# Giving up the five extra pairs of edge groups that pass 4 builds as matrices

## What was changed

The five extra pairs are gathered in pass 4 like the others, and everything that built them goes: their codes, fills, copies, uses and sums, their columns in the small constant tiles, and one small load at the start. The ten stored pairs stay as they are.

```diff
-X_EVERY, X_FIRST, X_N = 20, 21, 5
-X_PAIRS = range(X_FIRST, PAIRS, X_EVERY)
...
-L_PAIRS = [G_PAIRS, [h for h in G_PAIRS if h not in X_PAIRS]]
+L_PAIRS = [G_PAIRS, G_PAIRS]
...
-            act.dma_start(by_pair(staging_x), in_extra(dst[0:1, :]).rearrange("o d s -> (o d) s").partition_broadcast(P)
-                          ).then_inc(s_idx, 16)
...
-                if p == 3 and h == PAIRS // 2:
-                    built_setup(dve, in_extra, [x[:, 0:X_COLS] for x in d_tmp], x_first, x_lo, x_codes, x_w)
...
-                if p == 4:
-                    if h - 1 in X_AT:
-                        extra_take(dve, X_AT[h - 1])
-                    if h - 2 in X_AT:
-                        extra_sum(dve, X_AT[h - 2])
-                    if h in X_AT:
-                        extra_codes(dve, X_AT[h])
-                    if X_AT.get(h + 1, 1) % RANGES == 0:
-                        extra_lo(dve, X_AT[h + 1] // RANGES)
...
-                if p == 4 and h in X_AT:
-                    extra_fill(pe, X_AT[h], 0)
-                if h in D_PAIRS or p == 4 and h in X_PAIRS:
-                    if h in D_PAIRS:
-                        pe.wait_ge(a_taken, sums_taken(p, unit))
-                    else:
-                        pe.wait_ge(x_summed, X_PAIRS.index(h) * 2 + 2)
+                if h in D_PAIRS:
+                    pe.wait_ge(a_taken, sums_taken(p, unit))
...
-                if p == 4 and h in X_AT:
-                    extra_fill(pe, X_AT[h], 2)
-                if p == 4 and h - 1 in X_AT:
-                    extra_use(pe, X_AT[h - 1])
```

More of the change, by code:

```diff
@@ L99 @@
 AGG_AT = {next(g for g in range(GROUPS + SLOTS) if g % SLOTS == SLOTS - 1 and g > LIMIT[k]): k for k in range(BLKS)}
-X_EVERY, X_FIRST, X_N = 20, 21, 5
-X_PAIRS = range(X_FIRST, PAIRS, X_EVERY)
-X_COLS = len(X_PAIRS) * PU
-X_UNITS = len(X_PAIRS) * 2 * RANGES
-X_AT = {X_EVERY * (k // (2 * RANGES)) + k % (2 * RANGES) * X_EVERY // (2 * RANGES): k for k in range(X_UNITS)}
-L_PAIRS = [G_PAIRS, [h for h in G_PAIRS if h not in X_PAIRS]]
+L_PAIRS = [G_PAIRS, G_PAIRS]
 SLOW_RING = 1
@@ L168, in gnn @@
         base = sb("base", [P, GROUPS])
-        basei = sb("basei", [1, PAIRS + D_COLS + X_COLS], I32)
+        basei = sb("basei", [1, GROUPS + BASES], I32)
         ident = sb("ident", [P, P])
@@ L265, in gnn @@
         h1 = acc[:, 2, 0:NP].rearrange("p (t f) -> p t f", f=F)
[L266 to L269, removed]
+        D_BANK = 3
         y_sum = view(9824, BT, F)
[L271 to L279, removed]
         staging_f = view(11280, D_COLS).bitcast(I32)
@@ L359, in gnn @@
         raw_ready, act_counts, dve_counts = sems("raw_ready", A_SLOTS), sem("act_counts"), sem("dve_counts")
-        x_taken, x_used, x_summed = (sem(f"x_{x}") for x in ("taken", "used", "summed"))
         s_mean = sem("s_mean")
@@ L550, in start_dve_votes @@
             done(dve, dve.tensor_scalar(iota_h[:, TILES:], iota_h[:, 0:936 - TILES], float(TILES), None, ALU.add))
-            dve.wait_ge(s_idx, 80)
+            dve.wait_ge(s_idx, 64)
             done(dve, dve.tensor_scalar(dstf[:, :], local[:, :].bitcast(I32), float(FRONT), None, ALU.add))
@@ L599, in start_dve_votes @@
             done(dve, dve.tensor_scalar(d_first, staging_f, float(FRONT), None, ALU.add))
-            done(dve, dve.tensor_scalar(x_first, staging_x, float(FRONT), None, ALU.add))
             done(dve, dve.tensor_tensor(by_pair(codef[:, 0:D_COLS]), in_dense(dstf[:, :]), by_pair(d_first), ALU.subtract))
-            done(dve, dve.tensor_tensor(by_pair(codef[:, D_COLS:D_COLS + X_COLS]), in_extra(dstf[:, :]), by_pair(x_first), ALU.subtract))
-            done(dve, dve.tensor_reduce(stat[:, DEV:DEV + 1], codef[:, 0:D_COLS + X_COLS], AX_X, ALU.max))
+            done(dve, dve.tensor_reduce(stat[:, DEV:DEV + 1], codef[:, 0:D_COLS], AX_X, ALU.max))
             done(dve, dve.tensor_scalar(stat[:, MAXL:MAXL + 1], stat[:, DEV:DEV + 1], 1.0 - TW, stat[:, MAXL:MAXL + 1],
                                         ALU.add, ALU.max))
-            done(dve, dve.tensor_reduce(stat[:, DEV:DEV + 1], codef[:, 0:D_COLS + X_COLS], AX_X, ALU.min))
+            done(dve, dve.tensor_reduce(stat[:, DEV:DEV + 1], codef[:, 0:D_COLS], AX_X, ALU.min))
             done(dve, dve.tensor_scalar(stat[:, MAXL:MAXL + 1], stat[:, DEV:DEV + 1], -1.0, stat[:, MAXL:MAXL + 1],
@@ L1453, in late_dve @@
                 dense_setup(dve)
-            else:
-                extra_lo(dve, 0)
             places = {}
@@ L1463, in late_dve @@
                     places[h] = load_bases(dve, PAIRS + D_PAIRS.index(h) * PU)
-                if p == 4 and h in X_PAIRS:
-                    places[h] = load_bases(dve, PAIRS + D_COLS + X_PAIRS.index(h) * PU)
-                if p == 3 and h == PAIRS // 2:
-                    built_setup(dve, in_extra, [x[:, 0:X_COLS] for x in d_tmp], x_first, x_lo, x_codes, x_w)
                 if h >= LATE_LAG:
@@ L1530, in dense_setup @@
             done(dve, dve.tensor_copy(basei[:, PAIRS:PAIRS + D_COLS], d_first[0:1, :]))
-            done(dve, dve.tensor_copy(basei[:, PAIRS + D_COLS:PAIRS + D_COLS + X_COLS], x_first[0:1, :]))
         def half_lo(dve, half):
@@ L1538, in half_lo @@
                                       d_w[i][:, at:at + 1], ALU.is_equal, ALU.mult)
[L1540 to L1547, removed]
         def unit_codes(dve, n):
@@ L1559, in unit_codes @@
             ins.then_inc(code_ready, 1)
[L1561 to L1588, removed]
         def takes_before(p, k):
@@ L1633, in late_pe @@
                     unit_fill(pe, build, 0)
-                if p == 4 and h in X_AT:
-                    extra_fill(pe, X_AT[h], 0)
-                if h in D_PAIRS or p == 4 and h in X_PAIRS:
-                    if h in D_PAIRS:
-                        pe.wait_ge(a_taken, sums_taken(p, unit))
-                    else:
-                        pe.wait_ge(x_summed, X_PAIRS.index(h) * 2 + 2)
+                if h in D_PAIRS:
+                    pe.wait_ge(a_taken, sums_taken(p, unit))
                     pe.wait_ge(late_added, m - LATE_BANKS + 1)
                     for o in range(2):
-                        sums = (d_sum if h in D_PAIRS else x_sum)[:, o, :].rearrange("p (u r w) -> p u r w", u=U, r=RELS)
+                        sums = d_sum[:, o, :].rearrange("p (u r w) -> p u r w", u=U, r=RELS)
                         for r in range(RELS):
@@ L1681, in unit_fill @@
                 mm.then_inc(a_filled, 1)
[L1683 to L1702, removed]
         def unit_use(pe, p, k):
```

## The computation

```python
def _rgcn_conv(x, src, dst, edge_type, edge_weight, W, root, bias):
    xj = x[src]
    m = jnp.zeros((xj.shape[0], W.shape[2]), dtype=x.dtype)
    for r in range(W.shape[0]):                      # 4 relations
        mask = (edge_type == r).astype(x.dtype)[:, None]
        m = m + mask * (xj @ W[r])
    m = m * edge_weight[:, None]
    out = jax.ops.segment_sum(m, dst, num_segments=x.shape[0])
    return out + x @ root + bias
...
ew = (edge_weight - edge_weight.min()) / (edge_weight.max() - edge_weight.min() + 1e-08)
h = jax.nn.relu(_rgcn_conv(x, src, dst, edge_type, ew, W1, root1, b1))     # pass 3
h = _rgcn_conv(h, src, dst, edge_type, ew, W2, root2, b2)                  # pass 4
```

## The kernel as it stood

| what | us |
|---|---|
| three timed runs | 3853.79, 3855.22, 3859.17 |
| the profiled execution, its own time | 3859.21 |
| its span in the trace | 3857.4 |
| first gather of pass 4 starts | 2952.16 |
| last gather of pass 4 starts | 3841.63 |
| busy over the span: TensorE | 3538.8 (92%) |
| GpSimd | 2659.4 (69%) |
| VectorE | 2279.7 (59%) |
| ScalarE | 2043.6 (53%) |

### Its profile

One profiled execution on the slowest core, in us unless ns is written; L12 is line 12 of the kernel. 1 busy time (PEld: TensorE's weight loads), 2 busy tenths in 40 slices (PEclk: granted clock), 3 DMA queues, 4 the chain that ended last, 5 costly groups with the idle time before them and its releaser, 6 DMA issues. The chain is left out here.

```text
span 3857.4 us, 69331 instructions
## 1 busy us (share of the span) xinstructions
PE 3538.8 (92%) x23096; PEld 3078.6 (80%) x23096; DVE 2279.7 (59%) x7830; ACT 2043.6 (53%) x4824; POOL 2659.4 (69%) x2744
## 2 busy tenths in 40 slices
PE   6999999999999999799978999899996989988898
PEld 5999888888887888588857777777775888888887
DVE  6999998999976555766664454544441333333232
ACT  4555555555546555556665555555545545454543
POOL 5777777777753666365547777777776777777776
PEclk8999999999999999799989999999997999999898
DMA  7666666666665666466634455445543445555453
GB/s 231 190 189 193 185 188 191 185 187 191 186 207 132 156 157 160 109 166 171 167 108 162 160 171 167 163 167 172 168 163 116 152 156 170 160 159 170 149 170 118
DMA packets 438617, 642.37 MB, mean 167 GB/s; under 512 B 266274, under 2 KB 310818, under 8 KB 438115
## 3 DMA queue, kind: packets, MB, share of 16 engines
q1 hardware_dynamic: 310162, 375.66, 30.6%
q0 software_dynamic: 100880, 235.32, 23.3%
q10 hardware_dynamic: 27202, 26.78, 2.3%
HBM read 468.80 MB, written 168.73 MB: 165 GB/s over the span
## 5 line engine op out<-in xcount | busy, mean ns | idle before, releaser
L652 POOL DMA_INDIRECT work<-table_rel,reli x1462 | 1385.7, 948 | 493.3 <-issue 437.9
L652 POOL DMA_INDIRECT work<-table_pre,srci x831 | 820.6, 987 | 263.3 <-issue 263.0
L1654 PE MATMUL bank<-work 128*128 128x72 f32 x2928 | 405.2, 298 | 184.3 <-DMA work<-table_rel,reli 184.3
L1654 PEld LDWEIGHTS bank<-work 128*128 128x128 f32 x2928 | 395.3, 214 | 221.5 <-DMA work<-table_rel,reli 214.5
L2660 ACT ACTIVATE work<-iota,local 128x72 f32<-128x72 f32 x1464 | 377.9, 342 | 323.9 <-PE bank L1654 322.8
L2665 ACT ACTIVATE work<-work,ew,src_both 128x72 f32<-128x72 f32 x1464 | 514.9, 434 | 6.1
L1406 PE MATMUL bank<-counts,piece_hi 128*128 128x468 f32 x1176 | 463.7, 394 | 17.7 <-issue 9.6
L1034 ACT ACTIVATE X<-bank 128x468 uint8<-128x468 f32 (+1 forms) x624 | 327.6, 543 | 258.5 <-PE bank L976 254.1
L1406 PE MATMUL bank<-counts,piece_lo 128*128 128x468 f32 x1176 | 449.7, 382 | 0.0
L937 PE MATMUL bank<-w_both,work 128*128 128x256 f32 x1664 | 433.0, 386 | 18.1 <-DVE work L871 9.2
L949 PE MATMUL bank<-work 128*128 128x64 f32 x3328 | 398.0, 273 | 6.1 <-DVE hist L818 5.6
(11 more groups left out here) (326 smaller groups left out, 6085.2 us busy)
## 6 DMA issues: line engine op xcount, KB each, us to landing
work<-ea_cols SPq DMA_DIRECT2D x208, 256.0 KB, 3.0
kept<-work SPq DMA_DIRECT2D x50, 880.0 KB
kept<-w_both SPq DMA_DIRECT2D x50, 880.0 KB
work<-kept SPq DMA_DIRECT2D x50, 880.0 KB
w_both<-kept SPq DMA_DIRECT2D x50, 880.0 KB
adj<-X SPq DMA_DIRECT2D x156, 225.0 KB
work<-adj SPq DMA_DIRECT2D x60, 585.0 KB
work<-table_rel,reli POOLq DMA_INDIRECT x1462
```

The lines of the kernel that those rows point to most:

```text
L652: pool.indirect_dma_start(into[:, u, :], None, tables[p], bass.IndirectOffsetOnAxis(ap=idx_of(p)[:, t:t + 1].bitcast(U32), axis=0)).then_i ...
L1654: mm = pe.matmul(bank[4 + m % LATE_BANKS][:, 0:PAIR_WIN], late_gat[n % LATE][:, u, :], late_hot[:, n % LATE_HOTS, u * PAIR_WIN:(u + 1) * P ...
```

## Measured

The kernel now needs 1.3% more time.

The kernel after takes 3904.12 us (median of six runs, 3900.76 to 3905.32), the kernel before 3854.5 us in its six (3848.16 to 3859.17). The ratio is 1.0129, with a 95% interval from 1.0116 to 1.0142: 49.6 us slower, or 1.3 per cent, and clear of the noise.

The account below looks back on a forecast made before the run. The prediction took pass 4 to be bound by GpSimd's issue of gathers: 3855.2 us before, plus 50.1 us for 40 gathers, less 1.5 us at the end, gives 3903.8 us. It predicted 3904 us, range 3898 to 3909 us.

Parts of the forecast that it names:

- The work taken away: Pass 4: TensorE's extra matrices (133.0 us) and products (179.5 us) and VectorE's copies lie beside the gathers, not setting the pace.
- time that TensorE holds GpSimd up: Pass 4, before the change: TensorE holds GpSimd's gathers up for 2.1 us in all.
- small gain at the end: End of pass 4: without extra units, the pair before the last is done when the last lands; 1 to 2 us saved.
- The term of 50.1 us: Pass 4: 5 pairs of 8 gathers add 40 gathers on GpSimd at 1.252 us each.
- The strongest rival: Pass 4: without extra units' traffic, 751 gathers fit at 1.186 us each, about 3855 us; chances: same 0.02, faster 0.01.

## Looking back

### Why the prediction was right

**The cause.** The change put 40 gathers on the engine that sets the pace of pass 4, and each costs about 1.25 us there. GpSimd issues the gathers of pass 4 without a break, 711 before and 751 after. With the 40 left out of the kernel after (its five pairs then multiply rows that an earlier pair left in the buffers) it took 3852.0 us, with 20 left out 3876.1 us, and with none left out 3904.1 us. From the first gather of pass 4 to the last, the traces of the three have 887.8, 911.8 and 936.9 us: 24.0 us for the first twenty and 25.0 us for the second. The timed medians give 24.1 and 28.0 us, on average 52.1 / 40 = 1.30 us a gather; what they have over the traces lies outside this stretch or in the spread of the runs, some 5 us in each kernel. The first gather of pass 3 alone, up to which all three do the same work, starts at 1986.1 us in the trace without the 40 and at 1991.9 us in that of the kernel after.

**The work taken away was free, but with little to spare.** The prediction held that the 312.5 us of TensorE's extra products and VectorE's copies lie beside the gathers and give nothing back. Shown from both sides: with 40 gathers the kernel takes 3904.1 us without the matrix work and 3904.9 us with it; without the 40 gathers it takes 3852.0 and 3854.5 us, which can't be told apart (ratio 0.9993, interval 0.9983 to 1.0002, so a price of up to 6.6 us isn't ruled out). TensorE's share of busy time in the middle of pass 4 was 636 of 700 us before the change, more than GpSimd's 530 us, and yet it had room: GpSimd's 170 us of "idle" there are the 0.3 us between one gather and the next, which come with every gather, while TensorE's missing 64 us were real waits for rows. Yet the room was small in places. The page before has seven gathers that followed on a signal of TensorE, 2.1 us in all; the prediction took them for time that TensorE holds GpSimd up. Each of them was no longer than the usual 0.3 us, so they cost GpSimd nothing, but by the profile TensorE freed these buffers only just in time. The chain of work that ended last, from 2950 to 3740 us, shows the same (shares of the chain; POOL work is the gathers, issue the pauses between them). Before the change:

```profile
by line: POOL work L652 53.0%; issue 17.4%; PE bank L1715 9.3%; PE bank L1654 6.3%; PE bank L1700 6.0%; PE bank L1690 3.5%; DMA work<-table_rel,reli 2.8%; PE bank L1645 1.3%; DMA table_rel<-work 0.4%; PE bank L2757 0.3%; POOLq L725 0.1%; PO
```

And after it:

```profile
by line: POOL work L631 75.0%; issue 24.2%; DMA work<-table_rel,reli 0.5%; PE bank L1574 0.3%; POOLq L704 0.2%
```

GpSimd and the pauses between its gathers are 70% of the chain before and 99% after. Without TensorE's part the time would not have been measurably shorter, as the kernel without the matrix work and without the gathers shows (3852.0 us); how much more of such work would have fitted no run shows.

**The sum.** The forecast was the time before, plus 40 gathers at the interval of the kernel before, less a small gain at the end: 3855.2 + 50.1 - 1.5 = 3903.8 us, and 3904.1 us were measured. That it came within 0.3 us is luck, as the runs of one kernel spread over 4.6 to 11 us; that it came within a few is not. The term of 50.1 us was 47.4 us between the first and the last gather of the two traces: 40 x 1.25 = 50.0 us, less 2.6 us because each of the others came 3.7 ns sooner (1.2491 us a gather after, 1.2528 us before). Whether that sooner pace is owed to the lighter pass is open. With the gathers added and all matrix work kept it was (3885.03 - 2946.64) / 750 = 1.2512 us, with neither (3830.59 - 2942.77) / 710 = 1.2505 us, and with half of the gathers 1.2491 us. The two kernels with matrix work are the two slowest, but each has one trace, and the two lie 1.6 ns apart, the second of them only 0.7 ns from the next; if it is a price of the matrix work, it is at most 2.6 us in the pass.

**The strongest rival** was that the extra units' traffic slows the gathers, so that without it 751 fit where 711 did, at 1.186 us each. The interval stayed at 1.249 us or more in every kernel, and in 700 us of pass 4 GpSimd issued 559 gathers before, 561 after, 560 without the 40 and 560 with both the 40 and the matrix work, with VectorE busy for 239, 73, 78 and 230 us. The Trainium skill, GPSIMD Engine Reference, section "Key points", says that GpSimd shares its SBUF interfaces with VectorE, with contention in some of VectorE's instructions; for the gathers of pass 4 no such effect shows in these counts. That holds for pass 4 alone. In passes 1 and 2 of the kernel before, gathers of the same 128 rows of 128 features took 1008 and 1014 ns, where those of passes 3 and 4 took 948 ns:

```profile
L652 POOL DMA_INDIRECT work<-table_pre,srci x831 | 820.6, 987 | 263.3 <-issue 263.0 <-PE bank L959 0.3
L652 POOL DMA_INDIRECT work<-table_mean,srci x207 | 209.9, 1014 | 166.4 <-PE bank L1392 85.6 <-issue 55.7 <-DMA table_mean<-X 25.1
L652 POOL DMA_INDIRECT work<-table_gcn,srci x207 | 208.7, 1008 | 122.8 <-PE bank L1392 62.4 <-issue 57.1 <-DMA table_gcn<-work 3.3
```

VectorE was busy for 478 of 780 us there (1200 to 1980 us). So something in those passes lengthens a gather by 6 to 7 per cent, and the rival's mechanism can't be called impossible; what lengthens it was not tested.

**The small gain at the end** was estimated at 1 to 2 us and came out at 1.2 us (15.8 to 14.6 us behind the start of the last gather), but the reason given for it, that the extra units are gone, is not needed. With the units kept and the 40 gathers added the tail is 14.3 us. There pair 101 is gathered too, and the ten microseconds of its gathers give TensorE time to catch up after the last units and pair 100, whose matrix is loaded. With neither units nor those gathers it is 3845.1 - 3830.59 = 14.5 us. Either half of the change is enough.

**What stays open.** The runs show that a gather of pass 4 costs 1.25 us of GpSimd's time, with the matrix work beside it and without. They do not show what in a gather takes it. Its bytes are a small part at most: the gathers of pass 0 (`table_pre`, the first of the three rows above) fetch 128 rows of 256 features, twice the bytes, and took 987 ns in place of 948, or (820.6 + 263.0) / 831 = 1.304 us each with the pause. Its 128 rows and the instruction itself aren't told apart, since every gather here has 128 rows. The Trainium skill, DMA: Bandwidth & Descriptors, section "SWDGE vs HWDGE vs iDMA", says that descriptors of DMAs issued from GpSimd are computed there in software. The 944 to 948 ns that GpSimd is busy for each gather fit that, but do not show it.

### What to carry to other kernels

Find the engine that runs from the first to the last instruction of a pass without being held up by another, and count its instructions: here 40 more at 1.25 us each gave the answer to within a few microseconds, and a busy share did not, as TensorE was at 636 of 700 us and not the limit. Work that another engine does to spare the pace-setter (here 312.5 us of TensorE's products in place of 40 gathers) paid for itself, since that engine still waited 96.8 us in the pass; how near it is to holding the pace-setter up is seen in the waits and in the chain that ended last, not in the time. To tell a swap's two halves apart, run both missing corners, neither half and both.

### What the runs showed of the hardware that was not expected

The granted clock of TensorE in the same 700 us was 0.94 and 0.92 with the matrix work and 0.80 and 0.82 without it, as its busy time there fell from 636 and 623 us to 495 and 513 us; a mean between the levels of 1.2 and 2.4 GHz. The pair products took 345 ns each in the kernel after where they took 300 ns before, 338 ns without the 40 gathers and 307 ns with both the gathers and the matrix work. None of this cost time that could be measured, as TensorE still waited 286.7 us of pass 4 for gathered rows in the kernel after. The Trainium skill, TensorE: Matmul & The Clock Gate, section "Part 1: The HAM clock gate", says that the engine's resting state is the slow one and activity lifts it; the rows agree, with less busy time and a lower granted clock in the same two kernels. Taking work off TensorE made what was left of it slower. That it would matter in a pass that TensorE limits is an inference; no run here tests it.
